# Dummy products in TensorE's idle places, and the cosines and sines of a sparse layer gathered once

## The chip, the cores and the metric

The kernel runs on all 8 NeuronCores of one Trainium2 chip, four to a die (cores 0 to 3 and 4 to 7). Every core runs the same program; two cores share a batch, so the input differs in pairs. The metric is the device time in microseconds (us) of the slowest core. The engines of a core are named as the profile names them: PE (TensorE, the matmuls), PEld (TensorE's weight loads), DVE (VectorE), ACT (ScalarE), POOL (GpSimd) and SP (SyncE, which issues DMAs). Each runs its own stream in program order, and they wait for each other on semaphores.

## The reference

An input of 4 batches, 512 tokens of 128 features, goes through six sublayers. What matters for the change:

```python
x = x + 0.5 * _L0_ffn_ref(_layernorm(x), ...)   # causal attention, then a mixture of 8 experts, top 2
x = x + _L0_attn_ref(_layernorm(x), ...)        # full attention
x = x + 0.5 * _L0_ffn_ref(_layernorm(x), ...)   # the same ffn again
x = x + 0.5 * _L1_ffn_ref(_layernorm(x), ...)   # sparse attention
x = x + _L1_attn_ref(_layernorm(x), ...)        # additive attention and MLP, 4 layers
x = x + 0.5 * _L1_ffn_ref(_layernorm(x), ...)   # sparse attention again

def _rope(x, pos):                               # sparse attention, 64 of 128 features are rotated
    ang = pos.astype(jnp.float32)[..., None] * inv_freq          # 32 frequencies
    sin, cos = (jnp.sin(ang), jnp.cos(ang))
    x1, x2 = (x[..., :half], x[..., half:])
    return jnp.concatenate([x1 * cos - x2 * sin, x2 * cos + x1 * sin], axis=-1)

# sparse attention (_L1_ffn_ref): each of 8 experts takes its top 64 tokens by sigmoid(X @ Wr)
topk_vals, topk_I = jax.lax.top_k(logits.transpose(0, 2, 1), k)
Xg = jnp.take_along_axis(X, idx_flat[:, :, None], axis=1).reshape(B, E, k, H)
QKV = jnp.einsum('beki,eij->bekj', Xg, Wqkv)     # then rope(Q), rope(K), masked softmax, Wo, scatter back

# additive attention (_L1_attn_ref), one layer
q = _l2norm(h @ Wq[i] + bq[i], -1); kk = _l2norm(h @ Wk[i] + bk[i], -1)
A = _l2norm(q @ w_g[i] * SCALE, 1)
G = jnp.sum(A * q, axis=1)
out = G[:, None, :] * kk @ Wp[i] + bp[i] + q
x = x + out @ Wf[i] + bf[i]
x = x + gelu(_layernorm(x) @ W1[i] + b1[i]) @ W2[i] + b2[i]
```

## The kernel before

The program is a row of parts, each an `ExitStack` with one block per engine: setup and attention "mla1", experts "moe1", attention "att", attention "mla2", experts "moe2", sparse layer "mosa1", the additive stage "add" with its 4 layers, and sparse layer "mosa2", which also stores the output. The order of the work of each engine is written out by hand. An engine enters a part (`enter`) when all five have left the part before.

Tokens lie on the 128 partitions in 4 tiles of 128 (`NT`); where two halves are named, a half is 2 tiles (`HT`). All 8 PSUM banks are `k.bank`.

`keep_clock(pe, k, bank, n)` (line 130) issues n dummy products on PE: a bf16 128x128 weight, 512 moving columns, both from the all-zero tile `blank`, into a bank that nothing reads then. They stand in front of places where PE waits for another engine. Every one of them is listed by the profile at line 133.

The experts part (`experts`, name "moe1" or "moe2"). PE folds or joins weights for the sparse layers (`turn_values`, 8 products at L987, in moe1; `join_values`, 8 at L996, in moe2). DVE and POOL meanwhile compute the RMS norm of `y`; DVE writes `h` in two halves (L1138). PE transposes each half (L1213), ACT copies it as `hT` (L1110), and PE forms the gate logits (L1218): those of tiles 0 and 1 want the first half of `hT`, those of tiles 2 and 3 the second. Then come, expert by expert, `up` (L1226, 512 columns) and `down` (L1241).

The sparse part (`mosa`). DVE picks 64 tokens for each of 8 experts in 8 rounds of MAX and MATCH_REPLACE (L1499, L1501), then computes `chosen`, the scan `upto` and `rank` (L1509 to L1513). PE, which waits for the rounds, issues 4 dummies after each round: after all 8 in mosa2, after the last two in mosa1, where PE is busy with `fold_pe` (weight folds for the additive stage) before. After `rank`, PE transposes it (L1600), spreads it (L1606, L1607), gathers the tokens by one-hot products (`XG`, L1623), spreads once more, and gathers the cosines and sines into `TURN` (L1632). The table `rope` has the columns cos, cos, sin, sin (32 each) for a position, and is kept as three bf16 parts. TURN is 128 x 512: partitions in two groups of 64 rows (`ROT`), one for each half g of the experts; columns 0 to 255 (`GROUP`) take cos in both halves of 32 rows, columns 256 to 511 take sin. Then PE does the q, k products (L1648, 96 records), V (L1653) and the last spread (L1606, L1607). ACT copies XG (L1434), the `gate_sb` tiles (L1429) and TURN to `turn` (L1437). DVE computes `scatter` (L1525), waits for `s_qkps` and makes `rot_a`, `rot_b` and `turned` (L1532 to L1536), from which PE forms the scores (L1674). Ahead of L1648 PE waits for `s_xsb` (XG copied) and for `s_scatter` 3, since its products go to the banks of the third spread.

The additive part (`additive`). In each layer i, PE transposes, forms the heads (L2442) and, after `zp` is turned, the tails (L2454); a dummy or two follow; then it waits for `weight` (DVE, L2302) and forms `U` (L2466), the sums (L2471), turns the second half of `zp` (L2427), and forms G's product (L2475), the other tails, MIX (L2481) and KP (L2486). DVE goes on from U to G to `wG`, which MIX needs, and adds KP to `zb`. In layers 1 to 3 PE then folds the weights of the layer ahead; in layer 4 there is no layer ahead and 9 dummies stand there, before the transposes of `zn2` (L2427) and the MLP (L2494, L2528).

Of the kernel before, what the change touches and what calls it, by code (L numbers as in the profile page):

```python
# [23 lines left out]
NT = N // P  # L24
# [958 lines left out]
def turn_values(pe, k, banks):  # L983

    for g in range(2):
        for i in range(VALUE_GROUP):
            ins = pe.transpose(banks[g][:, D * i:D * i + D], k.w_qkv[:, VALUE_GROUP * g + i, 2 * D:3 * D], k.ident[:, :])  # L987
        ins.then_inc(k.values_ps, 1)
# [19 lines left out]
def experts(nc, k, a, name):  # L1008
# [4 lines left out]
    with ExitStack() as ctx:  # L1013
# [49 lines left out]
        with Part(k) as block:  # L1063
# [136 lines left out]
            def _(pe):  # L1200
# [5 lines left out]
                if name == "moe1":  # L1206
                    turn_values(pe, k, VALUES)
                else:
                    join_values(pe, k, VALUES)
                for i in range(HALVES):  # L1210
                    pe.wait_ge(s_h, i + 1)
                    for t in range(HT):
                        ins = pe.transpose(T[i][:, P * t:P * t + P], h[:, HT * i + t, :], k.ident[:, :])  # L1213
                    ins.then_inc(s_hps, 1)
                for t in range(NT):
                    if t % HT == 0:
                        pe.wait_ge(s_hsb, t // HT + 1)
                    ins = pe.matmul(G[:, EXPERTS * t:EXPERTS * t + EXPERTS], hT[:, P * t:P * t + P],  # L1218
                                    gate_w[:, :], start=True, stop=True)
# [48 lines left out]
def mosa(nc, k, name, make_rot, out=None, stored=None):  # L1268
# [6 lines left out]
    with ExitStack() as ctx:  # L1275
# [87 lines left out]
        with Part(k) as block:  # L1363
# [48 lines left out]
            def _(act):  # L1412
# [22 lines left out]
                gates(2)  # L1435
                act.wait_ge(s_tps, 1)
                act.copy(turn[:, :, :], both(TURN[:, :])).then_inc(s_tsb, 1)  # L1437
                act.wait_ge(s_qkps, 1)
# [23 lines left out]
            def _(dve):  # L1462
# [65 lines left out]
                for i in range(3):  # L1528
                    scatters(i)
                dve.wait_ge(s_tsb, 1)  # L1530
                dve.wait_ge(s_qkps, 1)
# [36 lines left out]
            def _(pe):  # L1568
# [26 lines left out]
                for r in range(ROUNDS - 2 if make_rot else 0, ROUNDS):  # L1595
                    pe.wait_ge(steps, round_done[r])
                    keep_clock(pe, k, bank[2], 4)
                pe.wait_ge(s_rkm, 1)
# [28 lines left out]
                pe.wait_ge(k.rope_made, 4)  # L1627
                for s in range(2):
                    for c in range(NT):
                        for part in range(3):  # L1630
                            for g in range(2):
                                ins = pe.matmul(TURN[ROT * g:ROT * g + ROT, GROUP * s:GROUP * s + GROUP],  # L1632
                                                k.rope_parts[:, part, c, ROT * s:ROT * s + ROT],
                                                onehot[:, c, GROUP * g:GROUP * g + GROUP],
                                                start=c + part == 0, stop=c + part == NT + 1)
                ins.then_inc(s_tps, 1)
# [18 lines left out]
                ins.then_inc(s_vps, 1)  # L1655
                pe.wait_ge(s_tsb, 1)
                spread(3)
# [347 lines left out]
def additive(nc, k, name="add"):  # L2005
# [6 lines left out]
    with ExitStack() as ctx:  # L2012
# [97 lines left out]
        with Part(k) as block:  # L2110
# [311 lines left out]
            def _(pe):  # L2422
# [7 lines left out]
                for i in range(DEPTH):  # L2430
# [26 lines left out]
                    if i == 0:  # L2457
                        keep_clock(pe, k, bank[5], 3)
                    turn_shifted(0)
                    keep_clock(pe, k, bank[5], 1)  # L2460
                    tails(0)
                    tails(1)
                    keep_clock(pe, k, bank[5], 2 if i == 0 else 1)
                    pe.wait_ge(w_ok.sem, w_ok(i, 1))
# [45 lines left out]
                    else:  # L2510
                        keep_clock(pe, k, bank[4], 9)
                    turn_normed(0)
                    if ahead < DEPTH:
                        fold_joined_tail(pe, k, JOIN, ahead)
                    if i == 0:
                        pe.wait_ge(w.mlp_in, MLP_IN)
# [76 lines left out]
```

## Time and profile before

| | |
|---|---|
| runs | 464.19, 455.56 and 464.21 us; median 464.19 |
| the profiled execution | 455.31 us; span of its slowest core 453.5 us (core 3) |
| spans of the cores | 444.9 to 453.5 us |
| busy on core 3 | PE 407.2 (90%), DVE 280.9 (62%), PEld 251.2, ACT 228.2, POOL 168.2 us |
| the chain that ended last, by engine | PE 59%, DVE 19%, ACT 11%, issue 4%, POOL 4% |
| mean granted clock of the cores | 0.985 to 1.000 |

The span runs from the first to the last instruction of a core; the device time of the same execution is 1.8 us longer. The granted clock is TensorE's, as a share of 2.4 GHz; 0.5 is 1.2 GHz. A row of the PE timeline holds a start, the time to the modelled end of the last product, and in brackets the idle time before it. Back-to-back products start before the modelled end of the one ahead.

### The profile page before, as it was taken

The page shows a single profiled execution, that of the slowest core. Times are in us where ns is not written, and L with a number is a line of the kernel's source. Part 1 is how long each engine was busy: PE and PEld are TensorE (multiplying, and loading weights), DVE is VectorE, ACT ScalarE, POOL GpSimd, SP SyncE. Part 2 cuts the span into 40 slices and gives each one's busy share as a digit, 9 for nine tenths or more (in the row PEclk, how much of TensorE's full clock was granted, in tenths as well). Part 3 has the DMA queues.
Part 4 walks back from the last instruction along what each step waited for, and adds up shares of the span by engine and source line. Part 5 has one row for each costly group of instructions (what it writes and reads, how often), then busy time and mean ns, then how long its engine had stood idle before and what let it go on. Part 6 is the DMA issues. An engine that isn't in the chain of part 4 may idle for free.

```text
span 453.5 us, 8850 instructions; the slowest of 8 cores (444.9 to 453.5 us)
## 1 busy us (share of the span) xinstructions
PE 407.2 (90%) x2987; PEld 251.2 (55%) x2987; DVE 280.9 (62%) x1069; ACT 228.2 (50%) x500; POOL 168.2 (37%) x428
## 2 busy tenths in 40 slices
PE   7878888999889999878889999998899999988797
PEld 3534335677323323534435777776687878673275
DVE  5787724227888761887725237944757585828933
ACT  1588764335488865588763325334363636351131
POOL 5284563431531020384563003501545352636100
PEclk9999998899999999999998999999999999989999
DMA  5750000000000000000001770000000000000000
GB/s 113 195 161 2 1 1 1 0 2 1 2 0 1 1 2 0 1 0 4 1 1 18 231 219 3 1 3 1 1 0 2 2 1 1 1 1 0 1 1 25
DMA packets 13948, 11.38 MB, mean 25 GB/s; under 512 B 1288, under 2 KB 12880, under 8 KB 13904
## 3 DMA queue, kind: packets, MB, share of 16 engines
q1 hardware_dynamic: 13216, 10.50, 8.3%
q8 instruction: 24, 0.39, 0.4%
q10 hardware_dynamic: 688, 0.33, 0.3%
q14 instruction: 20, 0.16, 0.1%
HBM read 10.56 MB, written 0.26 MB: 24 GB/s over the span
## 4 chain that ended last, share of the span: by engine, by line
PE 59%; DVE 19%; ACT 11%; issue 4%; POOL 4%; DMA 1%; POOLq 1%; DVEq 0%; ACTq 0%
PE bank L1226 7%; PE bank L890 7%; PE bank L1241 6%; PE bank L133 4%; PE bank L877 4%; PE bank L2494 4%; DVE att_rowmax L762 3%; ACT mla_probs L682 3%; PE bank L855 3%; PE bank L2528 3%; DVE mosa_work L1501 3%; ACT attn_kT L671 3%; PE bank L826 3%; DVE mosa_best L1499 2%; DVE masked L759 2%
## 5 line engine op out<-in xcount | busy, mean ns | idle before, releaser
L759 DVE CUSTOM_DVE_ANT_0 masked<-bank,mask_wide 128x512 bf16<-128x512 f32 (+3 forms) x128 | 57.4, 488 | 18.4 <-PE bank L855 17.2
L133 PE MATMUL bank<-blank 128*128 128x512 bf16 x209 | 56.9, 383 | 4.1 <-DVE mosa_work L1501 3.3
L682 ACT ACTIVATE mla_probs<-bank 128x512 f32<-128x512 f32 (+1 forms) x96 | 47.2, 530 | 19.6 <-PE bank L877 18.7
L762 DVE TENSOR_REDUCE att_rowmax<-bank 128x1 f32<-128x512 f32 x64 | 40.5, 683 | 8.0 <-PE bank L855 8.0
L682 ACT ACTIVATE att_probs<-bank 128x512 f32<-128x512 f32 x64 | 35.2, 616 | 11.1 <-PE bank L877 10.9
L855 PE MATMUL bank<-attn_kT,mla_qT_max 128*128 128x512 bf16 (+3 forms) x128 | 35.7, 302 | 2.9 <-DVE mla_rowmax L759 1.3
L877 PE MATMUL bank<-mla_qT,attn_kT 128*128 128x512 bf16 (+3 forms) x128 | 31.6, 301 | 5.6 <-ACT mla_probs L682 5.1
L603 POOL TENSOR_SCALAR_AFFINE_SELECT mla_probs<-mla_probs 128x128 f32<-128x128 f32 (+1 forms) x96 | 30.0, 330 | 17.0 <-ACT mla_probs L682 16.0
L1241 PEld LDWEIGHTS bank<-expert_w,moe_hidden 128*128 128x128 f32 x256 | 30.8, 192 | 6.8 <-issue 6.6
L1226 PE MATMUL bank<-moe_hT,expert_w 128*128 128x512 f32 x64 | 34.5, 674 | 0.0
L1119 ACT ACTIVATE moe_hidden<-bank 128x512 f32<-128x512 f32 x32 | 17.4, 595 | 33.3 <-PE bank L1226 33.3
L1176 DVE SCALAR_TENSOR_TENSOR y<-bank,moe_gates,y 128x128 f32<-128x128 f32 x48 | 13.5, 344 | 32.6 <-PE bank L1241 32.6
L133 PEld LDWEIGHTS bank<-blank 128*128 128x128 bf16 x209 | 18.9, 102 | 22.3 <-DVE mosa_work L1501 7.3
L1241 PE MATMUL bank<-expert_w,moe_hidden 128*128 128x128 f32 x256 | 30.8, 275 | 0.0
L826 PE MATMUL bank<-identb,attn_q_parts 128*128 128x128 bf16 x192 | 18.7, 220 | 8.2 <-POOL attn_q_parts L592 6.4
L855 PE MATMUL bank<-attn_kT,att_qT_max 128*128 128x512 bf16 x64 | 23.7, 381 | 2.3 <-DVE att_rowmax L762 1.7
L671 ACT COPY attn_kT<-bank 64x512 bf16<-64x512 bf16 x42 | 24.3, 579 | 0.3
L877 PE MATMUL bank<-att_qT,attn_kT 128*128 128x512 bf16 x64 | 23.8, 383 | 0.6 <-ACT att_probs L682 0.3
L890 PE MATMUL bank<-mla_probs,attn_v_ones 128*32 128x512 f32 (+3 forms) x256 | 22.2, 442 | 0.9 <-POOL mla_probs L603 0.9
L826 PEld LDWEIGHTS bank<-identb,attn_q_parts 128*128 128x128 bf16 x192 | 13.1, 97 | 17.0 <-POOL attn_q_parts L592 12.7
L855 PEld LDWEIGHTS bank<-attn_kT,mla_qT_max 128*128 128x128 bf16 x128 | 12.2, 97 | 18.6 <-issue 8.8
L877 PEld LDWEIGHTS bank<-mla_qT,attn_kT 128*128 128x128 bf16 x128 | 11.6, 97 | 17.8 <-ACT mla_probs L682 12.7
(416 smaller groups left out, 862.4 us busy)
## 6 DMA issues: line engine op xcount, KB each, us to landing
mosa_w_qkv<-in_L_ffn_Wqkv SPq DMA_DIRECT2D x1, 1536.0 KB
expert_w<-in_L_ffn_w SPq DMA_DIRECT2D x1, 1024.0 KB, 9.3
add_wp<-in_L_attn_Wp SPq DMA_DIRECT2D x4, 256.0 KB, 5.8
add_w<-in_L_attn_W SPq DMA_DIRECT2D x4, 256.0 KB, 7.8
add_w<-in_L_attn_W SPq DMA_DIRECT2D x1, 1024.0 KB, 8.7
mosa_w_out<-in_L_ffn_Wo SPq DMA_DIRECT2D x1, 512.0 KB
add_wqk<-in_L_attn_Wq SPq DMA_DIRECT2D x1, 512.0 KB, 4.7
add_wqk<-in_L_attn_Wk SPq DMA_DIRECT2D x1, 512.0 KB, 5.8
```

The source lines that it names most:

```text
L133: pe.matmul(bank[:, :], k.blank[:, 0:P], k.blank[:, :], start=True, stop=True)
L603: pool.affine_select(out=own, in_=own, compare_op=ALU.is_ge, fill=0.0, base=0, pattern=[[0, len(kts)], [1, P]], channel_multiplier=-1).the ...
L671: ins = act.copy(kT[own, p % KEY_BUFS, i - 1, :], TK[own, :])
L682: act.activation(probs[:, g % 2, 2 * (p % 2) + j, at[kt]:at[kt] + w], s2_bank("score", p, r)[:, 0:w], ACT.Exp).then_inc(probs_sb.sem, 1)
L759: dve.tensor_tensor_reduce(k.masked[:, n % 4, 0:keys(t)], S1[n % 3][:, 0:keys(t)], k.mask_wide[:, N - keys(t):N], 1.0, NEG, ALU.add, ALU.m ...
L762: dve.tensor_reduce(row, S1[n % 3][:, 0:keys(t)], AX.X, ALU.max).then_inc(max_read.sem, 1)
L826: ins = pe.transpose(dst[:, P * t:P * t + P], parts[:, t, 2 * p:2 * p + 2, :].rearrange("p h s -> p (h s)"), k.identb[:, :])
L855: ins = pe.matmul(S1[n % 3][:, 0:keys(t)], qT_max[:, p % QUERY_BUFS, P * t:P * t + P], kT[:, p % KEY_BUFS, j, 0:keys(t)], start=True, stop ...
L877: ins = pe.matmul(out[:, col:col + w], kT[:, p % KEY_BUFS, j, P * kt:P * kt + P], qT[:, buf, p % 2, q_from(kt):N], start=True, stop=True)
L890: ins = pe.matmul(AV[32 * j:32 * j + 32, q_from(kt):N], v_ones[:, kt, 4 * g + j, :], probs[:, g % 2, j, at[kt]:at[kt] + w], start=kt == ke ...
L1226: ins = pe.matmul(hid_bank(e, c)[:, :], w1[:, e, P * c:P * c + P], hT[:, :], start=True, stop=True)
L1241: ins = pe.matmul(dst, hidden[:, e % 2, c, P * t:P * t + P], w2[:, e, c, :], start=c == 0, stop=c == CH - 1)
```

## The change

In words: `keep_clock` is called in more places, or with larger numbers, and the sparse layer gathers 64 columns of the table (cos, sin) in place of 128. The new TURN holds 256 columns: in each group of 64 rows the first 32 are cosines and the other 32 sines. ACT's copy of TURN is gone; DVE makes 8 copies of 32 x 256 from PSUM into `turn`, two of each piece, before `rot_a`. The semaphore `s_tsb` now counts to 2.

```diff
@@ -1205,13 +1205,16 @@
                               stop=True).then_inc(k.router_ps, 1)
                 if name == "moe1":
                     turn_values(pe, k, VALUES)
+                    keep_clock(pe, k, bank[5], 5)
                 else:
                     join_values(pe, k, VALUES)
+                    keep_clock(pe, k, bank[5], 3)
                 for i in range(HALVES):
                     pe.wait_ge(s_h, i + 1)
                     for t in range(HT):
                         ins = pe.transpose(T[i][:, P * t:P * t + P], h[:, HT * i + t, :], k.ident[:, :])
                     ins.then_inc(s_hps, 1)
+                    keep_clock(pe, k, bank[5], 1)
                 for t in range(NT):
                     if t % HT == 0:
                         pe.wait_ge(s_hsb, t // HT + 1)
@@ -1433,8 +1436,6 @@
                 act.wait_ge(s_xps, 1)
                 act.copy(xg[:, :], XG[:, :]).then_inc(s_xsb, 1)
                 gates(2)
-                act.wait_ge(s_tps, 1)
-                act.copy(turn[:, :, :], both(TURN[:, :])).then_inc(s_tsb, 1)
                 act.wait_ge(s_qkps, 1)
                 act.copy(rest[:, :, :], both(RESTS[:, :])).then_inc(s_restsb, 1)
                 act.wait_ge(s_vps, 1)
@@ -1527,7 +1528,14 @@
 
                 for i in range(3):
                     scatters(i)
-                dve.wait_ge(s_tsb, 1)
+                dve.wait_ge(s_tps, 1)
+                for g in range(2):
+                    first, second = (slice(ROT * g + ROT // 2 * i, ROT * g + ROT // 2 * (i + 1)) for i in range(2))
+                    dve.tensor_copy(turn[first, 0, :], TURN[first, 0:GROUP])
+                    dve.tensor_copy(turn[second, 0, :], TURN[first, 0:GROUP])
+                    dve.tensor_copy(turn[first, 1, :], TURN[second, 0:GROUP])
+                    dve.tensor_copy(turn[second, 1, :], TURN[second, 0:GROUP]).then_inc(s_tsb, 1)
+                dve.wait_ge(s_tsb, 2)
                 dve.wait_ge(s_qkps, 1)
                 dve.tensor_tensor(rot_a[:, :, :], both(TURNS[:, :]), turn[:, 0:1, :].to_broadcast([P, 2, GROUP]), ALU.mult)
                 own(dve.tensor_tensor(rot_b[:, :, :], both(SWAPPED[:, :]), turn[:, 1:2, :].to_broadcast([P, 2, GROUP]),
@@ -1594,7 +1602,7 @@
                     keep_clock(pe, k, bank[2], 7)
                 for r in range(ROUNDS - 2 if make_rot else 0, ROUNDS):
                     pe.wait_ge(steps, round_done[r])
-                    keep_clock(pe, k, bank[2], 4)
+                    keep_clock(pe, k, bank[2], 4 if r < ROUNDS - 1 else 9)
                 pe.wait_ge(s_rkm, 1)
                 for c in range(NT):
                     ins = pe.transpose(RANKT[:, R // 2 * c:R // 2 * (c + 1)].bitcast(BF16), rank[:, P * c:P * c + P],
@@ -1625,14 +1633,13 @@
                 ins.then_inc(s_xps, 1)
                 spread(2)
                 pe.wait_ge(k.rope_made, 4)
-                for s in range(2):
-                    for c in range(NT):
-                        for part in range(3):
-                            for g in range(2):
-                                ins = pe.matmul(TURN[ROT * g:ROT * g + ROT, GROUP * s:GROUP * s + GROUP],
-                                                k.rope_parts[:, part, c, ROT * s:ROT * s + ROT],
-                                                onehot[:, c, GROUP * g:GROUP * g + GROUP],
-                                                start=c + part == 0, stop=c + part == NT + 1)
+                for c in range(NT):
+                    for part in range(3):
+                        for g in range(2):
+                            ins = pe.matmul(TURN[ROT * g:ROT * g + ROT, 0:GROUP],
+                                            k.rope_parts[:, part, c, ROT // 2:ROT // 2 + ROT],
+                                            onehot[:, c, GROUP * g:GROUP * g + GROUP],
+                                            start=c + part == 0, stop=c + part == NT + 1)
                 ins.then_inc(s_tps, 1)
 
                 pe.wait_ge(k.rot_made, 4)
@@ -1653,7 +1660,7 @@
                     ins = pe.matmul(V[half, D * (e // 2):D * (e // 2) + D], xg[:, MK * e:MK * e + MK],
                                     w_qkv[:, e, 2 * D:3 * D], start=True, stop=True)
                 ins.then_inc(s_vps, 1)
-                pe.wait_ge(s_tsb, 1)
+                pe.wait_ge(s_tsb, 2)
                 spread(3)
                 if make_rot:
                     fold_rows(pe, k, SCORES[0], 1)
@@ -2455,12 +2462,12 @@
                                   start=True, stop=True).then_inc(tail_ps.sem, 1)
 
                     if i == 0:
-                        keep_clock(pe, k, bank[5], 3)
+                        keep_clock(pe, k, bank[5], 6)
                     turn_shifted(0)
                     keep_clock(pe, k, bank[5], 1)
                     tails(0)
                     tails(1)
-                    keep_clock(pe, k, bank[5], 2 if i == 0 else 1)
+                    keep_clock(pe, k, bank[5], 3)
                     pe.wait_ge(w_ok.sem, w_ok(i, 1))
                     for t in range(NT):
                         ins = pe.matmul(U, src[:, t, :], weight[:, t:t + 1], start=t == 0, stop=t == NT - 1)
@@ -2508,10 +2515,12 @@
                         pe.wait_ge(ss_ok.sem, ss_ok(i, 3))
                         fold_joined_head(pe, k, JOIN, ahead)
                     else:
-                        keep_clock(pe, k, bank[4], 9)
+                        keep_clock(pe, k, bank[4], 13)
                     turn_normed(0)
                     if ahead < DEPTH:
                         fold_joined_tail(pe, k, JOIN, ahead)
+                    else:
+                        keep_clock(pe, k, bank[4], 3)
                     if i == 0:
                         pe.wait_ge(w.mlp_in, MLP_IN)
                     up(0, range(0, CH // 2))
```

Counted in dummies: moe1 gains 5 + 1 + 1, moe2 3 + 1 + 1, each sparse layer 5 (after the last round), layer 1 of the additive stage 3 + 1, layers 2 to 4 two each, layer 4 besides 4 + 3.

PE's order at the start of moe1, before and then of the changed kernel. `moe_h` is the normed input, L1213 and L1215 its transposes, L1218 and L1221 the gate logits, L1226 and L1229 the first `up` products.

```order
L1204 MATMUL bank<-att_router,centre 128x8
L987 MATMUL bank<-ident,mosa_w_qkv 128x128 x8
L1213 MATMUL bank<-ident,moe_h 128x128 x4
L1218 MATMUL bank<-gate_w,moe_hT 128x8 x4
L1226 MATMUL bank<-moe_hT,expert_w 128x512 x4
```

```order
L1204 MATMUL bank<-att_router,centre 128x8
L987 MATMUL bank<-ident,mosa_w_qkv 128x128 x8
L133 MATMUL bank<-blank 128x512 x5
L1215 MATMUL bank<-ident,moe_h 128x128 x2
L133 MATMUL bank<-blank 128x512
L1215 MATMUL bank<-ident,moe_h 128x128 x2
L133 MATMUL bank<-blank 128x512
L1221 MATMUL bank<-gate_w,moe_hT 128x8 x4
L1229 MATMUL bank<-moe_hT,expert_w 128x512 x4
```

Seven dummies stand now between the weight turns and the gate logits, and the rest is as it was.

DVE's order in a sparse layer, from `scatter` to `turned`, before and then of the changed kernel.

```order
L1525 SCALAR_TENSOR_TENSOR mosa_scatter<-bank,slot,mosa_gate_sb 128x512 x3
L1532 TENSOR_TENSOR mosa_rot_a<-bank,mosa_turn 128x512
L1533 TENSOR_TENSOR mosa_rot_b<-bank,mosa_turn 128x512
L1536 TENSOR_TENSOR mosa_turned<-mosa_rot_a,mosa_rot_b 128x512
```

```order
L1534 COPY mosa_turn<-bank 32x256
L1535 COPY mosa_turn<-bank 32x256
L1536 COPY mosa_turn<-bank 32x256
L1537 COPY mosa_turn<-bank 32x256
L1534 COPY mosa_turn<-bank 32x256
L1535 COPY mosa_turn<-bank 32x256
L1536 COPY mosa_turn<-bank 32x256
L1537 COPY mosa_turn<-bank 32x256
L1540 TENSOR_TENSOR mosa_rot_a<-bank,mosa_turn 128x512
L1541 TENSOR_TENSOR mosa_rot_b<-bank,mosa_turn 128x512
L1544 TENSOR_TENSOR mosa_turned<-mosa_rot_a,mosa_rot_b 128x512
```

The eight copies stand behind the third `scatter` and ahead of `rot_a`. On PE the gather of TURN goes from 48 products to 24.

PE's order around U in layer 4 of the additive stage, before and then of the changed kernel (`add_weight` is what U waits for).

```order
L2454 MATMUL bank<-add_joined,add_zpT 128x256 x2
L133 MATMUL bank<-blank 128x512
L2466 MATMUL bank<-add_weight,y 128x1 x4
L2471 MATMUL bank<-add_part_sums,add_ones 128x3
L2427 MATMUL bank<-ident,add_zp 128x128 x2
```

```order
L2461 MATMUL bank<-add_joined,add_zpT 128x256 x2
L133 MATMUL bank<-blank 128x512 x3
L2473 MATMUL bank<-add_weight,y 128x1 x4
L2478 MATMUL bank<-add_part_sums,add_ones 128x3
L2434 MATMUL bank<-ident,add_zp 128x128 x2
```

Two more dummies stand ahead of U; nothing else has moved there.

## Rows read from the trace of the kernel before

**Rows 1.** Spans and mean granted clock of cores 2, 3 and 5.

```profile
core 2: 444.9 us, clock 1.000
core 3: 453.5 us, clock 0.985
...
core 5: 450.8 us, clock 0.992
```

**Rows 2.** Core 3 by stretches: busy time (instructions) by engine, PEclk, DMA, GB/s.

```profile
76.00:80.00 4.00, 4.00 (x8) 1.93 (x8) 2.62 (x21) 1.51 (x2) 0.00 (x0) 0.50 0.00 0
...
244.00:248.00 4.00, 3.70 (x14) 2.14 (x14) 1.86 (x18) 1.97 (x4) 0.00 (x0) 0.75 0.07 8
...
400.00:404.00 4.00, 4.00 (x14) 3.33 (x14) 0.00 (x0) 2.79 (x7) 2.05 (x3) 0.63 0.00 0
```

**Rows 3.** Timeline of core 2, PE: start, us, what, xcount, [idle before].

```profile
11.43 2.11 PE L133 MATMUL bank<-blank 128*128 128x512 bf16 x9
...
70.60 0.44 PE L1213 MATMUL bank<-ident,moe_h 128*128 128x128 f32 x2 [1.02 <-DVE moe_h L1138]
...
76.65 1.60 PE L1241 MATMUL bank<-expert_w,moe_hidden 128*128 128x128 f32 x12 [0.22 <-ACT moe_hidden L1119]
```

**Rows 4.** Timeline of core 3, PE: the start, moe1 and moe2.

```profile
14.61 2.11 PE L133 MATMUL bank<-blank 128*128 128x512 bf16 x9
...
73.78 0.44 PE L1213 MATMUL bank<-ident,moe_h 128*128 128x128 f32 x2 [1.03 <-DVE moe_h L1138]
...
82.73 1.50 PE L1241 MATMUL bank<-expert_w,moe_hidden 128*128 128x128 f32 x12
...
243.60 0.44 PE L1213 MATMUL bank<-ident,moe_h 128*128 128x128 f32 x2 [0.49 <-DVE moe_h L1138]
```

**Rows 5.** Timeline of core 3, PE: layer 4 ahead of its MLP.

```profile
397.77 0.44 PE L2427 MATMUL bank<-ident,add_zn 128*128 128x128 f32 x2 [0.99 <-DVE add_zn L2394]
398.86 1.41 PE L2494 MATMUL bank<-add_hT,add_w 128*128 128x256 f32 x4 [0.66 <-ACT add_hT L2227]
```

**Rows 6.** Chain that ended last, core 3, in moe1: start, us, what.

```profile
74.92 0.48 ACT moe_hT L1110
```

**Rows 7.** Timeline of core 3, PE and DVE, ahead of U in layers 2 and 4.

```profile
347.58 0.38 PE L133 MATMUL bank<-blank 128*128 128x512 bf16 x1
347.90 1.05 PE L2466 MATMUL bank<-add_weight,y 128*128 128x1 f32 x8
...
389.52 0.16 DVE L2302 TENSOR_TENSOR add_weight<-add_grade,add_inv_ss 128x4 f32<-128x4 f32 x1
...
389.58 0.38 PE L133 MATMUL bank<-blank 128*128 128x512 bf16 x1
389.79 0.99 PE L2466 MATMUL bank<-add_weight,y 128*128 128x1 f32 x8
```

**Rows 8.** Chain that ended last, core 3, in mosa2.

```profile
432.07 2.74 PE bank L1632 x48
434.81 2.80 PE bank L1648 x96
...
439.12 1.30 PE bank L133 x6
```

**Rows 9.** Timeline of core 3, DVE, in mosa2.

```profile
432.73 0.75 DVE L1525 SCALAR_TENSOR_TENSOR mosa_scatter<-bank,slot,mosa_gate_sb 128x512 f32<-128x512 f32 x1 [1.06 <-ACT mosa_gate_sb L1429]
437.73 0.69 DVE L1532 TENSOR_TENSOR mosa_rot_a<-bank,mosa_turn 128x512 f32<-128x512 f32 x1 [4.25 <-PE bank L1648]
...
439.05 0.69 DVE L1536 TENSOR_TENSOR mosa_turned<-mosa_rot_a,mosa_rot_b 128x512 f32<-128x512 f32 x1
...
444.12 0.43 DVE L1552 COPY mosa_probsT<-bank 64x256 f32<-64x256 f32 x1 [0.63 <-PE bank L1688]
```

**Rows 10.** Timeline of core 3, PE: PE after the last round, mosa1 and mosa2.

```profile
295.12 0.26 PE L1600 MATMUL bank<-identb,mosa_rank 32*128 32x32 bf16 x4 [0.37 <-DVE mosa_rank L1513]
...
427.29 0.26 PE L1600 MATMUL bank<-identb,mosa_rank 32*128 32x32 bf16 x4 [1.10 <-DVE mosa_rank L1513]
```

## The prediction

> **What bounds the kernel now.** I first read the view of the cores [rows 1]. The metric is the slowest core, and the spans differ by 8.6 us although all cores run one program: core 2 has 444.9 us at a granted clock of 1.000, core 3 has 453.5 us at 0.985, core 5 450.8 at 0.992. So the first question is where core 3 loses 8.6 us to core 2.
>
> The table by stretches shows the clock [rows 2]. On core 3 it is 0.50 of full speed (1.2 GHz) in 76 to 80 us, and partly low around 244 and 400 us. These are the starts of moe1 and moe2 and the MLP of layer 4; elsewhere behind the start the clock is full. What PE did before each fall is the same: it waited for short norms of DVE and POOL, with idle pieces of 1.03 us, 0.49 us and 0.99 plus 0.66 us [rows 4, 5], and the work between them was thin. Core 2 has the same idle piece, 1.02 us [rows 3], and kept the full clock. So the fall is not certain at such a place, and each core draws its own lot.
>
> The price comes from the two timelines. From the first transposes of moe1 to its first `down` product core 3 takes 82.73 - 73.78 = 8.95 us [rows 4] and core 2 takes 76.65 - 70.60 = 6.05 [rows 3]: the low clock costs 2.90 us. For the sum of the three falls I take the spans: 453.5 - 444.9 = 8.6 us, less the 3.18 us by which core 3 was behind at the first run of nine dummies (14.61 against 11.43 [rows 3, 4]), leaves 5.4 us. Those 3.18 us come from the start, where core 3's clock rose later; nothing is changed there.
>
> With a full clock, the end is set by a chain that goes through PE most of the time and changes over to DVE, ACT and POOL in the norms, so a dummy is free only if it ends before what PE waits for.
>
> **One dummy.** Nine in a row show 2.11 us [rows 3, 4], one alone 0.38 [rows 7]; (2.11 - 0.38) / 8 = 0.216 us each. The shown end of a product lies 0.38 - 0.216 = 0.16 us behind the point at which the next can start, so real room is the idle time shown plus 0.16.
>
> **The dummies, place by place.**
> - moe1, ahead of the transposes: 5 x 0.216 = 1.08 against 1.03 + 0.16 = 1.19. Free.
> - moe2: 3 x 0.216 = 0.65 against 0.49 + 0.16 = 0.65. Free, or late by a few hundredths.
> - The dummy after each half of the transposes: after the second, ACT needs 0.48 us for the second half of `hT` [rows 6], on which the later gate products hang. One dummy of 0.216 and the gate products of the first half fit roughly into it. Free; if not, 0.2 us in each experts part.
> - Layer 4: 13 dummies in place of 9 add 0.86 against 0.99 + 0.16 = 1.15; the three after the transposes add 0.65 against 0.66 + 0.16 = 0.82 [rows 5]. Free.
> - The last round of the sparse layers: 5 more, 1.08 us. In mosa2 the room is 1.10 + 0.16 = 1.26 [rows 10], free. In mosa1 PE comes late from its weight folds and the room is only 0.37 + 0.16 = 0.53 [rows 10]: 0.55 us too long, and `rank` is ready, so the gathers all start later. **+0.55.**
> - Ahead of U: in layer 4 `weight` is ready at 389.52 + 0.16 = 389.68 and the one dummy leaves PE free at 389.79, where U starts without idle time [rows 7]. Two more put U 0.43 us later. Behind U hang its copy on DVE, the sums, PE's turn of the second half of `zp`, G, MIX and KP, all of which follow at once. In layer 2 the dummy starts at 347.58 and U at 347.90 [rows 7]; three end at 347.58 + 0.65 = 348.23, which is 0.33 late. Layer 3 I take as layer 4; in layer 1 (one more dummy) DVE computes `zb` and is late itself, so 0. **+1.2** for 0.33 + 0.43 + 0.43, between 0 (all caught up by a later wait) and 1.5.
> - The dummies added ahead of the second transposes of layer 1 fill an idle time of the same kind; free.
>
> **The gather of TURN.** 48 products take 2.74 us [rows 8]; 24 take 1.37. But the q, k products behind them also wait for the third `scatter`, which ends at 432.73 + 0.75 = 433.48 [rows 9]. They start now at 434.81 - 0.16 = 434.65, then at about 433.54. That is 1.11 us, and 0.2 of the saving turns into a wait for DVE. **-1.1** in each sparse layer.
>
> **DVE's eight copies.** No row shows a 32 x 256 copy from PSUM. The nearest is the copy of 64 x 256, 0.43 us [rows 9]; eight of those are 3.4 us, and back to back they should take less. Below, I bound one by half of the product of 512 columns, 0.69 us [rows 9], or 0.34: 2.8 us. They lie in DVE's idle time of 4.25 us before `rot_a` [rows 9], of which 4.25 - 1.1 = 3.15 remain. At 0.43 they end 0.3 late. But `turned`, ready at 439.05 + 0.69 = 439.74, is not what PE comes to last: PE works off six dummies until 439.12 + 1.30 = 440.42 [rows 8], all moved forward by 1.1 with the rest. So 0.6 us lateness is covered. Cost 0; without this cover it would be 0.3 in each sparse layer. ACT loses its copy of TURN, which nothing queued behind it had waited for.
>
> **A rule beside it.** PE's busy share goes up, and all cores do the same. The Trainium skill, "TensorE: Matmul & The Clock Gate", in its part on the HAM clock gate, says that a peak-current limiter takes a whole die to 13/16 of the clock once three of its cores run dense matmuls, but that all-zero operands don't trip it. In the profiled execution all cores are at 0.985 or more [rows 1], although PE is busy 90% of the time, so this trace does not show that level; `blank` is zero, so by the rule the new dummies would not bring it on either.
>
> **The sum.** On core 3: 453.5 - 5.4 (the three falls of the clock) - 2.2 (TURN twice) + 0.55 (mosa1) + 1.2 (U) = 447.6 us. The other cores have their own falls removed, and core 5, which also started late, comes out the same: it has no fall in moe2 and a shorter one in moe1. So the slowest is a late starter at about 447.6. With the 1.8 us around the span the time is 449.4 us, against 455.31 for the profiled execution: -1.3%. One of the three runs, 455.56, agrees with the profiled one. The median, 464.19, and the highest lie 8.8 us above it, and nothing in this trace explains that.
>
> **The rivals.**
> 1. *Likeliest (0.57):* the falls are gone and the small costs are as above; 449.4 us, its own range 447.5 to 451.
> 2. *The dummies don't hold the clock (0.18).* Against it: the three places get 0.85 to 1.5 us more work of PE where it was idle 0.5 to 1.65. For it: core 3's clock fell at 0.49 us of idle in moe2 [rows 4], so short idle times suffice, and the sparse layers and the layers of the additive stage have some more. If one core keeps one fall, it costs some 1.3 to 2.9 us: 450.7 to 452.3. If none is removed, 455.3 - 0.4 = 454.9 us.
> 3. *Slower than the profiled run (0.17).* A die works at a lower clock for the whole program, which more matmul work on all cores could make frequent or no rarer. Its price is what the higher runs of before show, 8.8 us: 449.4 + 8.8 = 458.2, 0.6% above the profiled run. It decides as soon as half of the runs, as two of three before, are of this kind. By the page's rule on zero operands, named above, the dummies would not be its cause.
> 4. *No core starts late (0.08).* The 3.18 us are then gone too: 444.9 - 0.4 + 1.8 = 446.3 us. Against it: cores 3 and 5 both started late, and eight cores must all be lucky.
>
> **How the numbers follow.** I predict 449.4 us. The range reaches from case 4's neighbourhood over all of case 2 to case 3: 446.5 to 459. The likeliest's own is 447.5 to 451. About 2% is what a measurement of this kernel can tell from no change. Faster by over 2% than the 455.3 needs under 446.2, which only case 4 and the edge of case 1 reach: 0.13. Slower by over 2% needs 464.4, case 3 with further costs: 0.04. Within 2%: 0.83.
>
> **What would show it.** Right: every core's granted clock at 1.000 behind its start; rows of L133 x5, x3 and x13 in the idle places, the transposes of moe1 with no idle time over 0.2; from the first transposes of moe1 to the first `down` about 6.05 us on the slowest core too; the gather of TURN near 1.4 us with a short wait for DVE's `scatter` behind it; the eight copies under 3.4 us and `turned` before PE's dummies end; U starting 0.3 to 0.4 us behind `weight` in layers 2 to 4; in mosa1 the transposes of `rank` without idle time, 0.6 behind `rank`. Wrong: a clock under 1.000 around 76, 244 or 398 us; a clock that falls at a new place; PE waiting for `turned` ahead of the scores.

## The result and the profile after

| | before | changed |
|---|---|---|
| time, us | 455.51, 455.56 | 449.27, 449.48, 449.52 |
| profiled execution, us | 455.31 | 449.48 |
| its slowest span, us | 453.5 (core 3) | 447.7 (core 2) |

The ratio is 0.9866, with a 95% interval from 0.9837 to 0.9894: 1.3% faster, and well clear of no change. These are executions in which no core was held at a lower clock for long; in three of six (before: four of six) a pair of neighbouring cores was, and these took 461.8 to 462.0 us (before: 464.1 to 468.7), so that the medians over all six are 455.65 and 464.14.

The view of the cores, changed kernel:

```profile
core 2: 447.7 us, clock 1.000
core 3: 447.6 us, clock 1.000
core 4: 443.5 us, clock 0.999
core 5: 447.5 us, clock 1.000
```

The spread of 8.6 us [rows 1] has shrunk to 4.2 (the shortest is core 4 with 443.5), and in this execution no clock is under 0.999. The stretches that answer to [rows 2], on the slowest core (busy time and instructions of PE, PEld, DVE, ACT, POOL, then PEclk, DMA, GB/s):

```profile
76.00:80.00 4.00, 3.87 (x11) 1.60 (x11) 2.61 (x21) 2.56 (x5) 0.00 (x0) 1.00 0.00 0
...
244.00:248.00 4.00, 3.79 (x15) 1.86 (x14) 2.21 (x19) 3.56 (x6) 0.00 (x0) 1.00 0.62 193
...
400.00:404.00 4.00, 3.67 (x32) 3.40 (x33) 1.49 (x6) 1.64 (x3) 0.10 (x1) 1.00 0.00 0
```

The granted clock is 1.00 (2.4 GHz) where it was 0.50, 0.75 and 0.63. The timeline of PE on core 2: the start, moe1, mosa1's last round, U and the MLP of layer 4, and mosa2 (start, us, what, xcount, [idle before]):

```profile
14.87 2.11 PE L133 MATMUL bank<-blank 128*128 128x512 bf16 x9
...
72.85 1.24 PE L133 MATMUL bank<-blank 128*128 128x512 bf16 x5
74.05 0.44 PE L1215 MATMUL bank<-ident,moe_h 128*128 128x128 f32 x2
74.32 0.38 PE L133 MATMUL bank<-blank 128*128 128x512 bf16 x1
74.72 0.44 PE L1215 MATMUL bank<-ident,moe_h 128*128 128x128 f32 x2
...
80.09 2.05 PE L1244 MATMUL bank<-expert_w,moe_hidden 128*128 128x128 f32 x16 [0.22 <-ACT moe_hidden L1119]
...
289.32 2.75 PE L133 MATMUL bank<-blank 128*128 128x512 bf16 x12
292.01 0.26 PE L1608 MATMUL bank<-identb,mosa_rank 32*128 32x32 bf16 x4
...
385.81 0.81 PE L133 MATMUL bank<-blank 128*128 128x512 bf16 x3
386.45 0.95 PE L2473 MATMUL bank<-add_weight,y 128*128 128x1 f32 x8
...
394.38 0.44 PE L2434 MATMUL bank<-ident,add_zn 128*128 128x128 f32 x2
394.66 0.81 PE L133 MATMUL bank<-blank 128*128 128x512 bf16 x3
...
427.15 1.50 PE L1639 MATMUL bank<-mosa_onehot,rope_parts 128*64 128x256 bf16 x24
428.77 0.34 PE L1655 MATMUL bank<-mosa_xg,mosa_w_qkv 128*64 128x64 f32 x4
...
434.53 0.34 PE L1681 MATMUL bank<-mosa_turned 64*64 64x64 f32 x4
```

Core 2 is a late starter: its run of nine dummies begins at 14.87, against 11.43 on core 2 of before [rows 3]. From the first transposes of moe1 to the first `down` it takes 80.09 - 74.05 = 6.04 us, where core 3 of before took 8.95 [rows 4]. No idle time is listed before the transposes any more, nor at layer 4's MLP, where it was 0.99 and 0.66 [rows 5]. DVE on the same core:

```profile
290.91 0.41 DVE L1514 TENSOR_TENSOR mosa_rank<-mosa_upto,mosa_chosen 32x512 bf16<-32x512 bf16 x1
292.31 0.23 DVE L1516 COPY mosa_rankT<-bank 128x128 bf16<-128x128 bf16 x1 [0.98 <-PE bank L1608]
...
385.76 0.16 DVE L2309 TENSOR_TENSOR add_weight<-add_grade,add_inv_ss 128x4 f32<-128x4 f32 x1
...
387.44 0.16 DVE L2343 COPY add_u<-bank 128x1 f32<-128x1 f32 x1 [0.51 <-PE bank L2473]
...
427.88 0.75 DVE L1526 SCALAR_TENSOR_TENSOR mosa_scatter<-bank,slot,mosa_gate_sb 128x512 f32<-128x512 f32 x1 [1.06 <-ACT mosa_gate_sb L1432]
428.69 0.41 DVE L1534 COPY mosa_turn<-bank 32x256 f32<-32x256 f32 x1
429.12 0.41 DVE L1535 COPY mosa_turn<-bank 32x256 f32<-32x256 f32 x1
...
431.74 0.43 DVE L1537 COPY mosa_turn<-bank 32x256 f32<-32x256 f32 x1
432.20 0.69 DVE L1540 TENSOR_TENSOR mosa_rot_a<-bank,mosa_turn 128x512 f32<-128x512 f32 x1
...
433.52 0.69 DVE L1544 TENSOR_TENSOR mosa_turned<-mosa_rot_a,mosa_rot_b 128x512 f32<-128x512 f32 x1
```

Two places have a new wait. In mosa1 `rank` ends at 290.91 + 0.41 = 291.32 and PE comes to it at 292.01, 0.69 us behind, because it is still in its dummies (12 records are shown of the 4 + 9). In layer 4 `weight` ends at 385.92 and U begins at 386.45, 0.53 behind, where it was 0.11 [rows 7]; DVE now waits 0.51 us for U. In mosa2 the eight copies take 432.20 - 428.69 = 3.51 us, and `turned` ends at 434.21, 0.32 before PE takes it.

### The profile page after: what moved, and what is told of

Its sections match the earlier page's. It is cut to its first block, busy times and chain, and to the rows that moved or that the text cites. A ratio compares the mean times of both kernels' runs of the same rounds, so it can differ in the third digit from the quotient of the medians.

```text
span 447.7 us, 8808 instructions; the slowest of 8 cores (443.5 to 447.7 us)
## 1 busy us (share of the span) xinstructions
PE 401.7 (90%) x2940; PEld 249.1 (56%) x2978; DVE 287.7 (64%) x1085; ACT 226.4 (51%) x498; POOL 168.4 (38%) x428
## 4 chain that ended last, share of the span: by engine, by line
PE 63%; DVE 16%; ACT 13%; issue 4%; POOL 1%; DMA 1%; ACTq 0%; another core or an unknown queue 0%; DVEq 0%; POOLq 0%
PE bank L890 7%; PE bank L133 7%; PE bank L1244 6%; PE bank L1229 5%; PE bank L877 4%; DVE att_rowmax L762 4%; PE bank L2501 3%; ACT mla_probs L682 3%; PE bank L2537 3%; PE bank L855 3%; ACT attn_kT L671 2%; PE bank L826 2%; DVE masked L759 2%; PE bank L2461 2%; PE bank L816 2%
## 5 line engine op out<-in xcount | busy, mean ns | idle before, releaser
L133 PE MATMUL bank<-blank 128*128 128x512 bf16 x228 | 61.8, 382 | 6.3 <-DVE mosa_work L1502 3.3
L133 PEld LDWEIGHTS bank<-blank 128*128 128x128 bf16 x248 | 22.7, 101 | 25.8 <-DVE mosa_work L1502 7.3
L877 PE MATMUL bank<-mla_qT,attn_kT 128*128 128x128 bf16 (+3 forms) x118 | 28.2, 295 | 5.7 <-ACT mla_probs L682 5.2
L1229 PE MATMUL bank<-moe_hT,expert_w 128*128 128x512 f32 x64 | 29.9, 595 | 0.0
L855 PE MATMUL bank<-attn_kT,att_qT_max 128*128 128x512 bf16 x61 | 22.6, 381 | 2.9 <-DVE att_rowmax L762 2.0
L877 PE MATMUL bank<-att_qT,attn_kT 128*128 128x512 bf16 x60 | 22.3, 383 | 0.6 <-ACT att_probs L682 0.3
```

The costliest lines, as they stand in the source:

```text
L133: pe.matmul(bank[:, :], k.blank[:, 0:P], k.blank[:, :], start=True, stop=True)
L855: ins = pe.matmul(S1[n % 3][:, 0:keys(t)], qT_max[:, p % QUERY_BUFS, P * t:P * t + P], kT[:, p % KEY_BUFS, j, 0:keys(t)], start=True, stop ...
L877: ins = pe.matmul(out[:, col:col + w], kT[:, p % KEY_BUFS, j, P * kt:P * kt + P], qT[:, buf, p % 2, q_from(kt):N], start=True, stop=True)
L1229: ins = pe.matmul(hid_bank(e, c)[:, :], w1[:, e, P * c:P * c + P], hT[:, :], start=True, stop=True)
```

## The experiments

My theory was the prediction's sum: the dummies give back the low clock, the gather gives 1.1 us in each sparse layer, DVE's copies are covered, and U and mosa1 cost 1.75. The rivals: that the copies cost something that the gather hides; that dummies at one place only move the fall of the clock to another; and that the lower clock of a whole pair of cores follows from what the kernel does. In the diffs "-" is the kernel named ahead and "..." marks lines left out.

**e1, the changed kernel without the new gather (dummies only).**

```diff
+act.wait_ge(s_tps, 1)
+act.copy(turn[:, :, :], both(TURN[:, :])).then_inc(s_tsb, 1)
...
-dve.wait_ge(s_tps, 1)
-for g in range(2):
...
-dve.wait_ge(s_tsb, 2)
+dve.wait_ge(s_tsb, 1)
...
-ins = pe.matmul(TURN[ROT * g:ROT * g + ROT, 0:GROUP],
-                k.rope_parts[:, part, c, ROT // 2:ROT // 2 + ROT],
+ins = pe.matmul(TURN[ROT * g:ROT * g + ROT, GROUP * s:GROUP * s + GROUP],
+                k.rope_parts[:, part, c, ROT * s:ROT * s + ROT],
```

> The changed kernel with the old gather of TURN (48 products, ACT's copy), so the dummies alone. Theory (the gain is three falls of the clock less some late dummies; the gather gives 2.2 us beside it): the changed kernel's 449.3 us + 2.2 = 451.5 us, ratio to the kernel before 0.992, granted clock 1.000 on all cores behind their start. Rival (the gather carries the gain, the dummies only fill idle time): about 455.3 + 1.75 = 457 us, ratio 1.004, with the clock still falling on some cores.

Measured: 451.24 to 451.72 us, ratio 0.9914 [0.9900, 0.9929]. This is the 451.5 us expected: the dummies alone give 3.8 to 3.9 us of the 6, and the gather is worth 451.5 - 449.4 = 2.1 us on top. One part of the expectation missed: core 0 has a mean clock of 0.992 and 449.7 us. It stood at 0.50 from 9 to 13 us, in the start, where nothing was changed, and came out like a late starter.

**e2, the kernel before with the new gather alone:** the same edit in the other direction.

> The kernel before with the new gather of TURN and DVE's copies alone, no new dummy. Theory: 455.4 - 2.2 = 453.2 us, ratio 0.995, with the clock falling at moe1, moe2 and layer 4 on some cores as before. Rival (the gather carries the gain): 449.3 us, ratio 0.987.

Measured: 451.24 to 451.71 us, ratio 0.9916 [0.9898, 0.9933]: 3.8 us in place of 2.2. I missed by 1.6. Here is its slowest core (span 449.4), by stretches and by PE's timeline at the MLP of layer 4:

```profile
76.00:80.00 4.00, 4.00 (x6) 1.89 (x7) 2.62 (x21) 1.65 (x3) 0.00 (x0) 0.50 0.00 0
244.00:248.00 4.00, 3.94 (x14) 2.22 (x15) 1.88 (x17) 2.04 (x4) 0.00 (x0) 0.72 0.05 8
...
400.00:404.00 4.00, 4.00 (x32) 3.79 (x31) 0.58 (x2) 3.38 (x7) 0.42 (x1) 1.00 0.02 4
```

```profile
396.14 0.44 PE L2431 MATMUL bank<-ident,add_zn 128*128 128x128 f32 x2 [0.99 <-DVE add_zn L2398]
397.23 1.13 PE L2498 MATMUL bank<-add_hT,add_w 128*128 128x256 f32 x4 [0.66 <-ACT add_hT L2231]
```

The falls in moe1 and moe2 are there. In layer 4 the idle pieces are the same to the hundredth, 0.99 and 0.66, and yet the clock stays full, on all eight cores; three others fall in mosa2 instead, beginning at 418 to 421 us. So the gather gave its 2.2 and, on the slowest core, the layer 4 fall as well (about 1.4, from e11). The only edit ahead of layer 4 here is mosa1's gather; by what way it spares the clock in layer 4 isn't shown. The two parts of the change are not additive: 3.8 + 3.9 = 7.7 apart, 6.0 together, since either takes the layer 4 fall away.

**e3, the changed kernel without moe1's seven dummies.**

```diff
-keep_clock(pe, k, bank[5], 5)
...
-keep_clock(pe, k, bank[5], 1)
+if name == "moe2":
+    keep_clock(pe, k, bank[5], 1)
```

> The changed kernel without the seven dummies of moe1. Theory: some cores fall to half the clock for a while at the start of moe1 again; the slowest core pays 1.3 to 2.9 us: 450.6 to 452.2 us, ratio 0.990 to 0.993, and the cores that don't fall take the same time as in the changed kernel, since the dummies there are free. Rival (one remaining thin place does not matter, or the other dummies suffice): 449.3 us, ratio 0.987, no fall.

Measured: 452.05 to 452.44 us, ratio 0.9931 [0.9915, 0.9947]. PE on its slowest core:

```profile
74.09 0.44 PE L1214 MATMUL bank<-ident,moe_h 128*128 128x128 f32 x2 [1.03 <-DVE moe_h L1138]
...
76.64 6.59 PE L1229 MATMUL bank<-moe_hT,expert_w 128*128 128x512 f32 x8
83.06 1.17 PE L1244 MATMUL bank<-expert_w,moe_hidden 128*128 128x128 f32 x9
```

83.06 - 74.09 = 8.97 us with a granted clock of 0.50 in 76 to 80 us, 6.04 with the dummies: 2.93, and the span is 450.6 against 447.7, 2.9 longer. Seven of the eight cores fell, so the slowest nearly always pays.

**e4, the changed kernel with U's dummies as they were; e5, besides mosa1's last round as it was.**

```diff
-keep_clock(pe, k, bank[5], 3)
+keep_clock(pe, k, bank[5], 2 if i == 0 else 1)
```

```diff
-keep_clock(pe, k, bank[2], 4 if r < ROUNDS - 1 else 9)
+keep_clock(pe, k, bank[2], 4 if r < ROUNDS - 1 or make_rot else 9)
```

> The changed kernel without the dummies added ahead of U in the four layers. Theory: U starts 0.33, 0.43 and 0.43 us earlier in layers 2 to 4, so 449.3 - 1.2 = 448.1 us, ratio 0.984. Rival 1 (a later wait had swallowed the delay): 449.3 us, ratio 0.987. Rival 2 (these dummies hold the clock in the layers): the clock falls there on some cores and the time is 449.4 us or more.

> The changed kernel without the dummies added ahead of U (as e4) and without the five added in mosa1 after the last round; mosa2 keeps its five. Theory: the gathers of mosa1 start 0.55 us earlier than in e4, 448.0 - 0.55 = 447.45 us, ratio 0.983, and the clock stays at 1.000. Rival (the five dummies hold the clock in mosa1): a fall near 290 us on some cores and 448 us or more.

Measured: e4 448.01 to 448.38 us, ratio 0.9842 [0.9824, 0.9859]; e5 447.47 and 447.67 (a repeat of it, e10, 447.77). No clock fell in e4, so the dummies ahead of U held nothing: 449.4 - 448.1 = 1.3 us given away. mosa1's five cost 448.1 - 447.6 = 0.5. In e5's trace one core, 4, is under 0.999 (0.996): like e1's core 0 it stood at 0.50 in the start, from 10 to 12 us, and it isn't the slowest. e5 is the best of all kernels here, 7.8 us under the kernel before.

**e7, the changed kernel with four of the eight copies on ACT.**

```diff
+act.wait_ge(s_tps, 1)
+act.copy(turn[ROT:ROT + ROT // 2, 0, :], TURN[ROT:ROT + ROT // 2, 0:GROUP])
... three more of these, for the other pieces of group 1
-for g in range(2):
+for g in range(1):
```

> The changed kernel with four of the eight copies of TURN moved to ACT in each sparse layer. Theory (DVE's copies are covered by PE's dummies and the add_rows of ACT): 449.3 us, ratio 0.987, as the changed kernel, although rot_a then starts about 0.3 us earlier. Rival (the eight copies are on the path): up to 0.3 us less in each sparse layer, 448.7 us. A third case: ACT's copies of rest, v and gate_sb come later and cost 0.2 to 0.5 us.

Measured: 449.17 and 449.25 us, the changed kernel's time. One of ACT's copies, and `turned` (core 2):

```profile
428.44 0.36 ACT L1440 COPY mosa_turn<-bank 32x256 f32<-32x256 f32 x1 [0.85 <-PE bank L1644]
```

```profile
432.96 0.69 DVE L1549 TENSOR_TENSOR mosa_turned<-mosa_rot_a,mosa_rot_b 128x512 f32<-128x512 f32 x1
```

```profile
432.89 1.46 PE L133 MATMUL bank<-blank 128*128 128x512 bf16 x6
```

`turned` is ready at 433.65, and PE still works off its six dummies until 434.28: 0.63 us of room, where the changed kernel has 0.32. So `turned` is 0.3 us earlier against the scores, and the time is the same. The copies were covered, and their cost was 0.

**e8, the kernel before with only layer 4's dummies; e11, the same with mosa2's last round too.**

```diff
-keep_clock(pe, k, bank[4], 9)
+keep_clock(pe, k, bank[4], 13)
 turn_normed(0)
...
+else:
+    keep_clock(pe, k, bank[4], 3)
```

```diff
-keep_clock(pe, k, bank[2], 4)
+keep_clock(pe, k, bank[2], 9 if r == ROUNDS - 1 and not make_rot else 4)
```

> The kernel before with only the dummies of layer 4 (13 in place of 9, and 3 after the transposes). Theory: the fall there costs 1.4 us on the slowest core and goes away, the falls in moe1 and moe2 stay: 455.3 - 1.4 = 453.9 us, ratio 0.997. Rival (the fall moves to a later place or the dummies cost what they save): 455.3 us, ratio 1.000.

> The kernel before with the dummies of layer 4, as e8, and the five added in mosa2 after the last round. In e8 the fall in layer 4 was gone, but the clock fell at 421 to 427 us, in mosa2, on the cores looked at, and the slowest undisturbed core had 453.6 us against 453.8. Theory (a fall that is removed comes back at the next thin place): with both places filled the slowest core gains the 1.4 us: span 452.3 us, 454.0 us in all, ratio 0.997. Rival (the dummies of layer 4 cost what they save): 455.3 us and no fall behind 395 us.

Measured: in e8 every execution had a pair at the lower clock, so I read its undisturbed cores: the slowest is core 5 with 453.6 us, against 453.8 of before. Here is this core 5, then core 1 of e11, its slowest with 451.9:

```profile
396.00:404.00 8.00, 7.86 (x42) 5.25 (x41) 2.95 (x12) 4.90 (x11) 4.13 (x6) 1.00 0.00 0
...
424.00:428.00 4.00, 2.90 (x15) 0.88 (x13) 3.54 (x7) 1.17 (x2) 0.00 (x0) 0.88 0.00 0
428.00:432.00 4.00, 4.00 (x13) 1.33 (x11) 2.14 (x4) 0.45 (x1) 0.00 (x0) 0.69 0.02 4
```

```profile
76.00:80.00 4.00, 4.00 (x7) 1.93 (x8) 2.62 (x21) 1.51 (x2) 0.00 (x0) 0.50 0.00 0
244.00:248.00 4.00, 3.79 (x13) 2.14 (x14) 1.83 (x18) 2.05 (x4) 0.00 (x0) 0.74 0.04 6
396.00:404.00 8.00, 7.87 (x42) 5.32 (x41) 2.98 (x12) 5.00 (x11) 4.04 (x6) 1.00 0.00 0
416.00:428.00 12.00, 9.63 (x42) 3.30 (x43) 11.16 (x23) 1.17 (x2) 3.42 (x4) 1.00 0.00 1
```

In e8 the fall of layer 4 is gone and a new one stands in mosa2, at 424 to 432 us on core 5 and at 420 to 428 on the three other undisturbed cores (0, 1 and 4), where no core of before had one. It moved, and the gain was 0.2 us. With mosa2's dummies (e11) it is gone from both places: 453.62 to 454.08 us, slowest undisturbed core 452.4 against 453.9, 1.5 us. Its ratio, 0.998 [0.9942, 1.0019], holds no change too, so for this the traces speak and not the times.

**e6, e5 with 8 dummies in place of 6 at the start; e9, with 2; e10, e5 once more.** The start is where the late cores lose their 3 us.

```diff
-for _ in range(6):
+for _ in range(8):
     pe.matmul(k.bank[7][:, :], k.blank[:, 0:P], k.blank[:, :], start=True, stop=True)
```

> e5 with 8 in place of 6 dummies at the very start (setup), while PE waits for x. Theory: the late starters (slowest cores of every run here) get the full clock because PE has no idle piece before its first transposes; they rise at 7.5 us or earlier in place of 12.8 to 14.3, and the slowest core gains some 2.3 us: 445.2 us, ratio 0.978, spans of all cores within 1.5 us. Rival (the late rise has another cause, or x is only delayed): 447.4 us or up to 0.4 us more, with late starters as before.

> e5 with 2 in place of 6 dummies at the very start, the opposite of e6. In e6 the four cores at the full clock had spans of 442.5 to 443.0 us (as expected there), but 18 of 24 pairs of neighbouring cores had a granted clock of 0.81 from about 13 to 172 us and took 458 us. Theory (a pair is limited when both of its cores get the full clock early; a late riser protects its neighbour): every core rises at 12.8 us or later, no pair is limited, and each run takes as long as e5's slowest undisturbed core, 447.5 us (up to 448). Rival (the limit comes by chance or with the chip's temper): about one pair in four is limited, as in e5.

> e5 once more, as the neighbour of e9 on the same chip: 447.5 us where no pair is limited, and about one pair in four limited, by either theory.

Measured: in e6 every undisturbed core has 442.2 to 443.1 us, so no core starts late; but 18 of 24 pairs of neighbours were held at a lower clock, in all six executions, which took 460.15 us and more. e9 had 4 of 24 pairs and 447.69 to 448.21 in the others, ratio 0.9857 [0.9796, 0.9917]; e10 9 of 32 and 447.77. The cores of e6:

```profile
core 0: 458.0 us, clock 0.935
core 1: 458.2 us, clock 0.935
core 2: 443.0 us, clock 1.000
...
core 7: 458.3 us, clock 0.935
```

Core 0 of e6 by stretches, and the start of cores 0 and 2 of e10, one of a held pair and one not:

```profile
100.00:104.00 4.00, 4.00 (x21) 2.79 (x20) 1.13 (x4) 1.08 (x2) 0.00 (x0) 0.81 0.00 0
168.00:172.00 4.00, 3.91 (x22) 1.10 (x27) 3.18 (x6) 2.36 (x5) 0.88 (x4) 0.81 0.00 0
172.00:176.00 4.00, 4.00 (x31) 0.83 (x23) 2.71 (x5) 1.98 (x4) 0.00 (x0) 0.98 0.02 6
300.00:304.00 4.00, 3.57 (x25) 2.10 (x25) 3.47 (x8) 0.87 (x4) 0.62 (x2) 1.00 0.00 0
```

```profile
11.18 2.13 PE L133 MATMUL bank<-blank 128*128 128x512 bf16 x9
```

```profile
13.89 2.11 PE L133 MATMUL bank<-blank 128*128 128x512 bf16 x9
```

Two cores side by side are held at 0.81 from about 13 to 172 us, and then let go together. In e10 both cores of the held pair had started early (11.18 and 11.39), and in the other pairs at least one core was late, by up to 3 us. So in the traces of e6, e7, e8 and e10 an early start of both neighbours is what the six held pairs share. It is far from enough: seven pairs of early starters were not held, two in e6, three in e2 and one each in e1 and e4. And my theory for e9, that no pair is held where cores start late, missed: it had four held pairs. Of those I have no trace, but two of them ended at 461.8 to 462.6 us, against 457.4 to 458.1 for five of e5's seven held pairs, which points to late starters. What decides it stays open.

## Why the prediction was right or wrong

**The time: right.** 449.4 us was forecast and 449.3 to 449.5 measured.

**"About 2% is what a measurement of this kernel can tell from no change": this step failed, and with it the chances.** The undisturbed executions of the changed kernel agree within 0.3 us, and the interval of the ratio is 0.3% on either side. A gain of 1.3% is thus plainly a gain. I gave 0.83 to "within 2%", which was the size I expected, but by this step it read as a change nobody could see. The step should have taken its resolution from the two times shown that agree, 455.31 and 455.56, and not from the spread up to 464. The 0.13 for "faster by over 2%" had little behind it either: case 4's own 446.3 us is not under the 446.2 that it needed, and case 1's own range ends at 447.5.

**The falls, -5.4: held.** The three places show 1.00, and moe1 takes 6.04 us for the 6.05 forecast; e3 prices moe1 at 2.9; moe2's share was not taken apart. That the sum came out was partly luck in its layer 4 term: e8 shows that a fall taken from layer 4 alone turns up in mosa2, so the 1.4 us were earned by layer 4's and mosa2's dummies together. The prediction put "a clock that falls at a new place" among what would show it wrong, and saw mosa2's dummies only as free.

**One dummy, 0.216 us, and the free places: held.** Five in a row put the transposes of moe1 at 74.05 without idle time, and the part behind them takes what it took with a full clock.

**The gather, -1.1 twice: held with the dummies** (24 products in 1.50 us shown, then the wait for `scatter`; 2.1 by e1), **and not alone:** 3.8 by e2, since without dummies the layer 4 fall went away with it, on all eight cores, and three of them fell in mosa2 instead.

**DVE's copies, cost 0: held, its margin was mis-sized.** "Back to back they should take less" than 0.43 each failed: they start 0.44 apart on average, 3.51 us for eight. `turned` came 0.3 us before PE, and e7 shows that making it 0.3 earlier brings nothing.

**U, +1.2, and mosa1, +0.55: held.** 1.3 by e4, and 0.5 by e5. They are the part of the change that costs.

**Rival 3, a die at a lower clock, price 8.8: wrong in both.** It is a pair and not a die, in every case that the profiles show, although in other executions both pairs of a die were held (e5's at 493.01 us); it isn't for the whole program, as it ends at 172 us; and a held pair ended at 459.7 to 460.2 us against 447.6 for the slowest undisturbed core: 12.4. Set against an early core of the same kernel (444.1) it loses 16. The 8.8 was measured from a slowest core that had lost time in the falls, and without these it is larger: of the executions with a held pair, the change shortened 464.2 to 461.9, 2.3 us and not 6.0. The Trainium skill, "TensorE: Matmul & The Clock Gate", in its part on the HAM clock gate, tells of a limiter to 13/16 that takes a whole die once three cores run dense matmuls. The level agrees with the 0.81 here; the extent doesn't: two neighbours are held while the other two cores of their die stay at 1.000, as in e6. Whether dummies bring it on isn't shown: all six executions of e1, with every dummy, had no held pair in 24, the changed kernel 3 in 24, and before, in the three groups of runs, 39 in 156.

## What to carry to other kernels

Where cores that run one program differ, compare their timelines over the same piece before looking at any engine: a core that kept the clock prices the fall on its neighbour (2.9 us here, and the same 2.9 when the cure was taken away). Fill a thin stretch of PE only up to the idle time measured there, since dummies ahead of something that is ready cost their full length (1.8 us here, where the best version gains 7.8); and look at the next thin stretch too, since the fall can move there, as from layer 4 to mosa2 here.

Take the resolution of a measurement from executions that agree, and say "faster" or "slower" from that.

## What the runs showed of the hardware

- With idle pieces of only 0.5 to 1 us between thin work the granted clock went to 0.50, and moe1's first eight `up` products took 6.59 us (e3) in place of 3.68 (the changed kernel); and with the same idle pieces (0.99 and 0.66 us, layer 4) it fell in the kernel before and not in e2. What stands in one place doesn't decide it. How a core's lot is drawn isn't shown.
- A pair of neighbours was held at 0.81 for some 159 us (e6, e7, e8 and e10), and let go together at 172 us. In e6 the other pair of the same die kept 1.000. In e8 both held pairs fell to 0.81 once more later, and ended at 479.5 to 481.8 us.
- The late start, 3 us on some cores, went away with two more dummies ahead of the first products (e6). With it came more held pairs, 18 of 24 against 7 of 28 in e5 on the same chip (9 of 32 in e10 on another), so it was no gain.
- A copy of 32 x 256 from PSUM took DVE 0.41 to 0.43 us, as long as one of 64 x 256 [rows 9], and back to back they started 0.44 apart, so nothing overlapped; ACT took 0.36 (e7).
